# One wide attention product per window in place of eight narrow ones, and feed-forward on both sides of the candidate products

## The chip, the cores and the metric

The kernel runs on one core of one Trainium2 chip. The metric is the device time of one execution in microseconds, the median of three runs. TensorE is PE in the profile (its weight loads PEld), VectorE is DVE, ScalarE is ACT, GpSimd is POOL, SyncE is SP. One execution was taken by the hardware profiler; L426 is line 426 of the kernel before.

## The reference

The input x has 64 sequences of 128 time steps with 512 features. Three parts follow one another:

```
xz, xr, xh = seq @ W_z, seq @ W_r, seq @ W          # 512 x 512 each
z = sigmoid(xz_t + h @ U_z + vz)
r = sigmoid(xr_t + h @ U_r + vr)
hh = tanh(xh_t + r * h @ U + vh)                    # the candidate
h = (1 - z) * h + z * hh                            # 128 steps, one behind another
x = x + cumsum(h @ W_attn.T + bias)                 # in blocks of 512, here each row of h by itself
y = (x * ys) @ weight * d                           # "cond"
r = sigmoid(mix(y, mu_r) @ W_r.T)                   # "gate"
k = square(relu(mix(y, mu_k) @ W_k.T))              # "key"
x = x + r * (k @ W_v.T)                             # "value"
```

`mix` blends a time step with the one before it. The recurrence is the serial part: each step needs the state of the step before. Everything else can be done for many steps at a time. The weights of the attention product as they come to the kernel already hold the cumulative sum.

## The kernel before

Features lie on the 128 partitions (4 tiles of 128), and time x batch on the free axis. The 128 steps are cut into 16 windows of 8 steps; a window has 8 x 64 = 512 columns. All products are split into a high and a low part, which makes three matmuls of each. A product of the recurrence is 4 x 4 x 3 = 48 matmuls of 128 x 64 in f16 (`step_product`, L433, here called narrow). A product of a whole window is 48 matmuls of 128 x 512 (`passes`, L426 to L428, here called wide), 12 for each of the four output tiles m, which lie in the four PSUM banks `ps0` to `ps3`.

**PE** runs one written order. In window g it does the 8 steps of the recurrence for g and, between them, the feed-forward of window g - 1: hproj (the hidden projection of window g), cond, key, gate, value, and at the end rproj and zproj, the reset and update projections of window g + 1. One step (`step_products`) is four narrow products in a row: reset (`ps_r`), update (`ps_z`), attention of the step before (`ps_last`, `attend`) and candidate (`ps_c`). The reset product needs the state, high part first, low part for its last 16 matmuls (the third of three passes). The candidate product needs r*h in the same two parts. The attention product of window 0 alone is wide (`first_attn`), since window 0 keeps all its states in `first_states`; from window 1 on the state has one place, `now_parts`.

**DVE** has its own written order. For a step: `reset` adds the reset projection (L1219), waits for ACT's sigmoid and multiplies it with the state (L1228 writes the high part, L1232 the low one); `update` adds (L1219); `new_state` adds (L1219), waits for ACT's tanh, multiplies with the update gate (L1247), adds POOL's kept part into the high part (L1250) and the full state (L1251), and subtracts for the low part (L1263). `take_attended` (L1273) adds the attention product of a step into `att`, where the residual was loaded. Between them stand the window's operations on 512 columns: `style` (L1333; in window 1 L1326 and L1328), `take_cond`, `mix`, `take_value` (L1357), `take_proj` (L1282) and the splits into a low part (`split_lo`, L1307; for weights, in window 1, L1409).

**ACT** does the sigmoids (L812), tanh (L822) and the high parts, **POOL** `keep` (L1161, L1163), the squares (L1144), the low part of the squared key (L1153) and the residual addition (L1149). **SP** issues all DMAs: the six streamed weights are reloaded, 512 KB at a time, into three homes as their places come free. ACT, DVE, POOL and SP loop over windows; PE's program is written out for all 15.

```
def step_products(g, s):
    reset_update(g, s)
    if s > 0:
        attend(g, s - 1)
...
    candidate(g, s)
```

The wide blocks between the steps of window g were: behind step 0 hproj and cond 0, 1 (72 matmuls); then cond 2, 3; key 0, 1; key 2, 3 (24 each); gate 0, 1, 2; gate 3 and value 0, 1 (36 each); value 2, 3 (24); and behind step 7 rproj and zproj (96).

Of the kernel before, what the change touches and what calls it, by code (L numbers as in the profile page):

```python
# [46 lines left out]
def gru_ffn_kernel(nc, x, weights, small, bias_row, out):  # L47
    ctx = ExitStack()
    with ctx:
# [20 lines left out]
        now_parts = sb("now_parts", [P, 2, KT, B], F16)  # L70
        att = sb("att", [P, KT, N])
        first_states = att.rearrange("p k n -> p (k n)").bitcast(F16).rearrange("p (c k n) -> p c k n", c=2, k=KT)
# [10 lines left out]
        cond_sq = stages[0]  # L83

# [94 lines left out]
        def attended(g, s):  # L179

            return STEPS * (g - 1) + s + 1

# [84 lines left out]
        def _(sp):  # L267
# [3 lines left out]
            def load_res(g, m):  # L271
                sp.dma_start(x2[:, m], x[g][:, m]).then_inc(res_in[m], 16)

            def load_att(g, m):
                if isinstance(g, int) and g == 1:
                    sp.wait_ge(acc["attn"], KT)
                else:
                    sp.wait_ge(xs_done, tiles(g - 1, m))
                    sp.wait_ge(x2_done, tiles(g - 1, m))
                sp.dma_start(att[:, m], x[g][:, m]).then_inc(att_in[m], 16)  # L280

            def store_out(q, m):
                sp.wait_ge(out_ready, tiles(q, m))
                sp.dma_start(out[q][:, m], x2[:, m]).then_inc(out_stored[m], 16)
# [37 lines left out]

            def window(g, first=False):
                q = g - 1
                for m in range(KT):
                    load_att(g, m)
                if first:
                    load_weight("value")
                    store_split("gate")
                else:  # L330
                    for j in range(KT):
                        sp.wait_ge(acc["cond"], tiles(q, j))
                        load_split("gate", HOME["gate"], j)
                    for j in range(KT - 1):
                        sp.wait_ge(key_used, (KT - 1) * q + j + 1)
                        load_split("value", HOME["value"], j)
                    sp.wait_ge(acc["key"], tiles(q, KT - 1))
                    load_split("value", HOME["value"], KT - 1)

                def next_r(j):  # L340
                    sp.wait_ge(acc["gate"], tiles(q, j))
                    load_split("w_r", HOME["w_r"], j)

                def next_x(j):
# [1432 lines left out]
```

## Time and profile before

| | |
|---|---|
| median of 3 runs | 2020.42 us (2018.18 to 2024.34) |
| the profiled execution | 2020.19 us |
| its span on the core | 2018.2 us |
| granted clock of PE, share | 0.998 (the level of 2.4 GHz) |
| PE busy | 1986.7 us, 98% |
| DVE, ACT, POOL busy | 1278.5, 567.9, 476.6 us |
| instructions | 67589, of them 29952 matmuls |

A busy PE is not PE at its peak, since matmuls are pipelined and their ends are modelled. What a stretch costs is therefore read start to start.

### The profile page before, as it was taken

To read this page: it belongs to the slowest core of one execution; us is meant where nothing else is said; L and a number is where in the kernel's file an instruction comes from. 1 tells how busy PE (TensorE), PEld (TensorE's weight loads), DVE (VectorE), ACT (ScalarE), POOL (GpSimd) and SP (SyncE) were. 2 spreads that over 40 slices of the span, in tenths; PEclk is the share of its full clock that TensorE was granted. 3 is DMA by queue.
4 is the path that set the end of the run, shared out by engine and by line. 5 is a ranking of instruction groups with operands and counts; after the bars stand their busy time and mean duration, and the time that the engine had idled before them with its cause. 6 is when DMAs were issued, how large, how long until landed. Compare 5 with 4: busy or idle time off the path is not lost.

```text
span 2018.2 us, 67589 instructions
## 1 busy us (share of the span) xinstructions
PE 1986.7 (98%) x29952; PEld 1748.7 (87%) x29952; DVE 1278.5 (63%) x2285; ACT 567.9 (28%) x1120; POOL 476.6 (24%) x454
## 2 busy tenths in 40 slices
PE   8999999999999999999999999999999999999999
PEld 8878888888888888888888888888888888888888
DVE  5777666565665757656666566656656566575765
ACT  3234133131321313223132231313313132131324
POOL 0112313122140321403214032231312214032142
PEclk9999999999999999999999999999999999999999
DMA  7222634435344352443434444253443534435332
GB/s 295 106 106 75 227 110 127 147 108 164 99 137 137 111 163 93 141 135 126 139 106 140 132 128 140 94 165 109 127 147 100 167 110 136 140 107 166 129 108 83
DMA packets 82763, 266.30 MB, mean 132 GB/s; under 512 B 9297, under 2 KB 10449, under 8 KB 80082
## 3 DMA queue, kind: packets, MB, share of 16 engines
q1 hardware_dynamic: 82514, 262.32, 40.3%
q8 instruction: 236, 3.87, 0.8%
q14 instruction: 13, 0.11, 0.0%
HBM read 232.93 MB, written 29.36 MB: 130 GB/s over the span
## 4 chain that ended last, share of the span: by engine, by line
PE 89%; DVE 7%; issue 2%; ACT 1%; DMA 0%; DVEq 0%; SPq 0%; ACTq 0%
PE ps L426 20%; PE ps L428 19%; PE ps L427 19%; PE ps_c L433 8%; PE ps_r L433 8%; PE ps_z L433 7%; PE ps_last L433 7%; DVE x_parts L1307 1%; DVE work L1219 1%; DVE yy L1357 0%; DVE rh_parts L1228 0%; DVE work L1247 0%; ACT work L812 0%; PE ps_z L717 0%; ACT work L822 0%
## 5 line engine op out<-in xcount | busy, mean ns | idle before, releaser
L426 PE MATMUL ps<-x_parts,home 128*128 128x512 f32 (+1 forms) x1088 | 418.8, 385 | 3.0 <-issue 2.9
L428 PE MATMUL ps<-x_parts,home 128*128 128x512 f32 (+1 forms) x1088 | 411.6, 378 | 0.0
L427 PE MATMUL ps<-x_parts,home 128*128 128x512 f32 (+1 forms) x1088 | 410.9, 378 | 0.0
L1161 POOL TENSOR_TENSOR work<-work 128x256 f32<-128x256 f32 x127 | 105.3, 829 | 1255.5 <-ACT work L812 1255.5
L812 ACT ACTIVATE work<-work 128x256 f32<-128x256 f32 x254 | 105.8, 417 | 867.8 <-DVE work L1219 867.8
L426 PEld LDWEIGHTS ps<-x_parts,home 128*128 128x128 f32 x1088 | 206.0, 189 | 38.9 <-issue 3.8
L428 PEld LDWEIGHTS ps<-x_parts,home 128*128 128x128 f32 x1088 | 205.7, 189 | 38.8
L427 PEld LDWEIGHTS ps<-x_parts,home 128*128 128x128 f32 x1088 | 206.2, 189 | 35.9
L433 PE MATMUL ps_c<-rh_parts,w_u_h 128*128 128x64 f16 x6096 | 202.5, 193 | 11.2 <-issue 10.1
L433 PEld LDWEIGHTS ps_c<-rh_parts,w_u_h 128*128 128x128 f16 x6096 | 187.7, 98 | 15.5 <-issue 12.1
L433 PEld LDWEIGHTS ps_r<-now_parts,w_u_r 128*128 128x128 f16 x5712 | 173.2, 98 | 31.1 <-issue 31.1
L426 PE MATMUL ps<-a_parts,home 128*128 128x512 f32 (+1 forms) x512 | 199.4, 389 | 0.4 <-DVE yy L1555 0.3
L428 PE MATMUL ps<-a_parts,home 128*128 128x512 f32 (+1 forms) x512 | 196.2, 383 | 0.0
L427 PE MATMUL ps<-a_parts,home 128*128 128x512 f32 (+1 forms) x512 | 195.8, 382 | 0.0
L1219 DVE SCALAR_TENSOR_TENSOR work<-ps_r,unscale,rproj 128x256 f32<-128x256 f32 x127 | 61.1, 481 | 199.8 <-PE ps_r L433 199.8
L433 PE MATMUL ps_last<-now_parts,w_attn 128*128 128x64 f16 x5760 | 187.7, 193 | 0.0
L433 PE MATMUL ps_r<-now_parts,w_u_r 128*128 128x64 f16 x5712 | 187.3, 193 | 0.0
L433 PE MATMUL ps_z<-now_parts,w_u_z 128*128 128x64 f16 x5712 | 186.1, 193 | 0.0
L433 PEld LDWEIGHTS ps_last<-now_parts,w_attn 128*128 128x128 f16 x5760 | 176.3, 98 | 0.0
L433 PEld LDWEIGHTS ps_z<-now_parts,w_u_z 128*128 128x128 f16 x5712 | 174.8, 98 | 0.0
L1247 DVE TENSOR_TENSOR work<-work 128x256 f32<-128x256 f32 x127 | 75.2, 592 | 83.2 <-ACT work L822 83.2
L1307 DVE TENSOR_TENSOR x_parts<-raw,x_parts 128x512 fp32r<-128x512 f32 x124 | 118.7, 978 | 4.5 <-ACT x_parts L881 4.5
(150 smaller groups left out, 2903.0 us busy)
## 6 DMA issues: line engine op xcount, KB each, us to landing
home<-kept_cond SPq DMA_DIRECT2D x60, 512.0 KB, 4.7
home<-kept_key SPq DMA_DIRECT2D x60, 512.0 KB, 4.7
home<-kept_gate SPq DMA_DIRECT2D x60, 512.0 KB, 3.9
home<-kept_value SPq DMA_DIRECT2D x60, 512.0 KB, 3.8
home<-kept_w_r SPq DMA_DIRECT2D x56, 512.0 KB, 4.3
home<-kept_w_z SPq DMA_DIRECT2D x56, 512.0 KB, 4.7
raw<-x SPq DMA_DIRECT2D x64, 256.0 KB, 4.0
att<-x SPq DMA_DIRECT2D x60, 256.0 KB, 3.4
```

Source lines behind the costliest of these rows:

```text
L426: pe.matmul(ps_tile, w(0, k, m), data[:, 0, k], start=first, stop=False, **group)
L427: pe.matmul(ps_tile, w(0, k, m), data[:, 1, k], start=False, stop=False, **group)
L428: return pe.matmul(ps_tile, w(1, k, m), data[:, 0, k], start=False, stop=last, **group)
L433: return pe.matmul(ps_step[:, m], wt[w][:, wp, k, m * P:(m + 1) * P], data[:, dp, k], start=first, stop=last, skip_group_check=True)
L812: act.activation(buf, buf, ACT.Sigmoid).then_inc(done, 1)
L1161: pool.tensor_tensor(kept, zg, state, ALU.mult).then_inc(zh_done, 1)
L1219: dve.scalar_tensor_tensor(dst, ps_step, unscale[:, i:i + 1], at_step(proj, s), ALU.mult, ALU.add)\
L1247: dve.tensor_tensor(hc, hc, zg, ALU.mult).then_inc(zc_done, 1)
L1307: dve.tensor_tensor(dst[:, 1, m], src[:, m], dst[:, 0, m].bitcast(F32), ALU.subtract).then_inc(done, 1)
```

## The change

The state of all eight steps of a window is now kept in `hist`, so that the attention product of windows 0 to 14 is done once per window, 48 wide matmuls in f16 (`attn`), between the update and the candidate product of step 0 of the next window. ACT takes it out of PSUM (`take_attn`), and DVE adds the residual, which is loaded into `x2` a window ahead (`load_res`), in `style`. Only window 15 keeps the eight narrow products (`attend`). In the other seven steps of windows 1 to 14, where `step_products` had four narrow products in a row, PE now does reset and update, then a block of feed-forward, then the candidate, then another block. `key`, `gate` and `value` take a range of their parts for it. The orders of DVE, ACT and POOL are rewritten for windows 1 to 14; the last window keeps nearly its old ones.

```diff
+        hist = sb("hist", [P, 2, KT, N], F16)
...
+            def attn(q):
+                for m in range(KT):
+                    pe.wait_ge(taken["zproj"], tiles(q + 1, m))
+                    by_rows("attn", lambda wp, k, n: wt["attn"][:, wp, k, n * P:(n + 1) * P], hist, m, range(KT))
...
+            def window(g, first=False):
...
+                reset_update(g, 0)
+                ready("attn")
+                attn(q)
+                candidate(g, 0)
+                hidden_proj(g)
+                ready("cond")
+                cond(q, 0, every, first=first)
+                cond(q, 1, front, first=first)
+                reset_update(g, 1)
+                cond(q, 1, back, first=first)
+                cond(q, 2, front, first=first)
+                candidate(g, 1)
+                cond(q, 2, back, first=first)
+                cond(q, 3, every, first=first)
+                reset_update(g, 2)
+                ready("key")
+                key(q, 0, every, first)
+                candidate(g, 2)
+                key(q, 1, every, first)
+                key(q, 2, front, first)
+                reset_update(g, 3)
+                key(q, 2, back, first)
+                key(q, 3, front, first)
+                candidate(g, 3)
+                key(q, 3, back, first)
+                ready("gate")
+                gate(q, 0, every, first=first)
+                reset_update(g, 4)
+                gate(q, 1, every, first=first)
+                candidate(g, 4)
+                gate(q, 2, every, first=first)
+                gate(q, 3, front, first=first)
+                reset_update(g, 5)
+                gate(q, 3, back, first=first)
+                ready("value")
+                value(q, 0, front, first)
+                candidate(g, 5)
+                value(q, 0, back, first)
+                value(q, 1, every, first)
+                reset_update(g, 6)
+                value(q, 2, every, first)
+                candidate(g, 6)
+                value(q, 3, every, first)
+                reset_update(g, 7)
+                reset_proj(g + 1, every)
+                candidate(g, 7)
+                update_proj(g + 1, every)
...
+            def take_attn(q, m, first=False):
...
+                    act.wait_ge(out_ready, tiles(q - 1, m))
+                act.wait_ge(acc["attn"], tiles(q, m))
...
+            def style(q, m):
+
+                dve.wait_ge(taken["attn"], tiles(q, m))
+                dve.wait_ge(res_in[m], 16 * (q + 1))
+                dve.tensor_tensor(x2[:, m], x2[:, m], y_now[:, m], ALU.add).then_inc(x2_done, 1)
+                dve.wait_ge(x2_done, tiles(q, m))
+                dve.tensor_tensor(by_time(y_now[:, m]), by_time(x2[:, m]), over_time(ys[:, m]), ALU.mult)\
+                    .then_inc(xs_done, 1)
...
             def window(g):
+                q = g - 1
+                keep(g, 0)
+                keep(g, 1)
+                keep(g, 2)
+                keep(g, 3)
+                for m in range(KT):
+                    square(q, m)
+                lo_kact(q, 0)
+                lo_kact(q, 1)
+                keep(g, 4)
+                lo_kact(q, 2)
+                lo_kact(q, 3)
+                keep(g, 5)
+                residual(q, 0)
+                residual(q, 1)
+                keep(g, 6)
+                residual(q, 2)
+                residual(q, 3)
+                keep(g, 7)
...
+                for j in range(KT):
+                    sp.wait_ge(acc["rproj"], tiles(g + 1, j))
+                    load_split("cond", HOME["cond"], j)
+                for m in range(KT):
+                    load_res(g, m)
```

In window 1, where the last weights are split, DVE now splits the first two gate tiles before step 3's reset chain, the other two before its `new_state`, and the value tiles between `new_state` of step 4 and `reset` of step 5.

The places of the change as the built program has them. First PE, step 6 of window 2, before (`now_parts` and `rh_parts` are the state and r*h, `w_attn` the attention weights):

```order
L433 MATMUL ps_r<-now_parts,w_u_r 128x64 x48
L433 MATMUL ps_z<-now_parts,w_u_z 128x64 x48
L433 MATMUL ps_last<-now_parts,w_attn 128x64 x48
L433 MATMUL ps_c<-rh_parts,w_u_h 128x64 x48
L426 MATMUL ps<-a_parts,home 128x512
L427 MATMUL ps<-a_parts,home 128x512
L428 MATMUL ps<-a_parts,home 128x512
...
L433 MATMUL ps_r<-now_parts,w_u_r 128x64 x48
```

and now, the same step (L400 is the narrow matmul, L393 to L395 the wide ones; `hist` is the state):

```order
L400 MATMUL ps_r<-hist,w_u_r 128x64 x48
L400 MATMUL ps_z<-hist,w_u_z 128x64 x48
L393 MATMUL ps<-a_parts,home 128x512
L394 MATMUL ps<-a_parts,home 128x512
L395 MATMUL ps<-a_parts,home 128x512
...
L400 MATMUL ps_c<-rh_parts,w_u_h 128x64 x48
...
L400 MATMUL ps_r<-hist,w_u_r 128x64 x48
```

The narrow run of 192 matmuls became one of 96 and one of 48, with 12 wide ones (value tile 2) between them.

Second DVE, step 6 of a steady window, from the splits of the next x to the low part of the new state, before:

```order
L1307 TENSOR_TENSOR x_parts<-raw,x_parts 128x512
L1306 REGISTER_ALU
L1307 TENSOR_TENSOR x_parts<-raw,x_parts 128x512
L1219 SCALAR_TENSOR_TENSOR work<-ps_c,unscale,hproj 128x256
L1246 REGISTER_ALU
L1247 TENSOR_TENSOR work<-work 128x256
L1250 SCALAR_TENSOR_TENSOR now_parts<-work 128x256
L1251 SCALAR_TENSOR_TENSOR work<-work 128x256
L1263 TENSOR_TENSOR now_parts<-work,now_parts 128x256
L1357 TENSOR_TENSOR yy<-yy,ps 128x512
```

and now (L1297 is the addition, L1325 the multiply with the gate, L1328 the high part, L1335 the low part, L1412 `take_value`, L1368 a split):

```order
L1368 TENSOR_TENSOR x_parts<-raw,x_parts 128x512
L1367 REGISTER_ALU
L1368 TENSOR_TENSOR x_parts<-raw,x_parts 128x512
L1297 SCALAR_TENSOR_TENSOR work<-ps_c,unscale,hproj 128x256
L1412 TENSOR_TENSOR yy<-yy,ps 128x512
L1324 REGISTER_ALU
L1325 TENSOR_TENSOR work<-work 128x256
L1328 SCALAR_TENSOR_TENSOR hist<-work 128x4x64
L1329 SCALAR_TENSOR_TENSOR work<-work 128x256
L1335 TENSOR_TENSOR hist<-work,hist 128x4x64
```

`take_value` of tile 2 moved from behind the low part to between the addition and the multiply, and `take_attended` (L1273) is gone.

## Rows read from the trace of the kernel before

**Rows 1.** The page: busy time, and the chain that ended last

```profile
PE 1986.7 (98%) x29952; PEld 1748.7 (87%) x29952; DVE 1278.5 (63%) x2285; ACT 567.9 (28%) x1120; POOL 476.6 (24%) x454
...
PE 89%; DVE 7%; issue 2%; ACT 1%; DMA 0%; DVEq 0%; SPq 0%; ACTq 0%
```

**Rows 2.** Timeline of PE, step 3 of window 7: start, duration, instructions

```profile
918.76 1.57 PE L433 MATMUL ps_r<-now_parts,w_u_r 128*128 128x64 f16 x48
...
922.97 1.56 PE L433 MATMUL ps_c<-rh_parts,w_u_h 128*128 128x64 f16 x48
924.37 0.47 PE L426 MATMUL ps<-b_parts,home 128*128 128x512 f32 x1
...
929.94 1.22 PE L433 MATMUL ps_r<-now_parts,w_u_r 128*128 128x64 f16 x36
```

**Rows 3.** Timeline of PE, window 1, step 0, to step 1

```profile
128.55 0.38 PE L426 MATMUL ps<-att,w_attn 128*128 128x512 f16 x1
...
138.91 1.56 PE L433 MATMUL ps_c<-rh_parts,w_u_h 128*128 128x64 f16 x48
140.31 0.47 PE L426 MATMUL ps<-x_parts,home 128*128 128x512 f32 x1
...
156.76 1.43 PE L433 MATMUL ps_r<-now_parts,w_u_r 128*128 128x64 f16 x43
```

**Rows 4.** Timeline of PE: first product of windows 1, 2, 5, 6, 15

```profile
125.74 0.93 PE L433 MATMUL ps_r<-att,w_u_r 128*128 128x64 f16 x26
...
257.80 0.87 PE L433 MATMUL ps_r<-now_parts,w_u_r 128*128 128x64 f16 x24
...
628.79 0.87 PE L433 MATMUL ps_r<-now_parts,w_u_r 128*128 128x64 f16 x24
...
751.08 0.90 PE L433 MATMUL ps_r<-now_parts,w_u_r 128*128 128x64 f16 x25
...
1863.52 0.84 PE L433 MATMUL ps_r<-now_parts,w_u_r 128*128 128x64 f16 x23
```

**Rows 5.** Timeline of PE: two candidate products with a pause

```profile
964.75 0.35 PE L433 MATMUL ps_c<-rh_parts,w_u_h 128*128 128x64 f16 x6 [1.07 <-issue]
...
1059.59 0.81 PE L433 MATMUL ps_c<-rh_parts,w_u_h 128*128 128x64 f16 x22
1061.65 0.52 PE L433 MATMUL ps_c<-rh_parts,w_u_h 128*128 128x64 f16 x12 [1.25 <-issue]
```

**Rows 6.** The page's DMA queues: that of the instructions

```profile
q8 instruction: 236, 3.87, 0.8%
```

**Rows 7.** Timeline of DVE and PE, step 7 of window 2

```profile
356.31 0.42 DVE L1228 TENSOR_TENSOR rh_parts<-work 128x256 f16<-128x256 f32 x1 [0.48 <-ACT work L812]
...
356.79 0.38 PE L433 MATMUL ps_c<-rh_parts,w_u_h 128*128 128x64 f16 x7
```

**Rows 8.** Timeline of DVE and POOL, step 7 of window 7

```profile
976.29 0.48 DVE L1219 SCALAR_TENSOR_TENSOR work<-ps_c,unscale,hproj 128x256 f32<-128x256 f32 x1 [0.45 <-PE ps_c L433]
977.26 1.19 DVE L1247 TENSOR_TENSOR work<-work 128x256 f32<-128x256 f32 x1 [0.48 <-ACT work L822]
978.48 0.42 DVE L1250 SCALAR_TENSOR_TENSOR now_parts<-work 128x256 f16<-128x256 f32 x1
...
970.08 1.66 POOL L1149 TENSOR_TENSOR x<-x,yy 128x512 f32<-128x512 f32 x1 [2.28 <-DVE yy L1357]
```

**Rows 9.** Timeline of DVE, step 4 of window 7, beside POOL

```profile
935.77 0.47 DVE L1219 SCALAR_TENSOR_TENSOR work<-ps_c,unscale,hproj 128x256 f32<-128x256 f32 x1
...
938.25 1.15 DVE L1250 SCALAR_TENSOR_TENSOR now_parts<-work 128x256 f16<-128x256 f32 x1
...
940.68 1.33 DVE L1263 TENSOR_TENSOR now_parts<-work,now_parts 128x256 f16<-128x256 f32 x1
```

**Rows 10.** Timeline of DVE, window 1: a style; the value split

```profile
134.21 0.69 DVE L1326 TENSOR_TENSOR x<-x,yy 128x512 f32<-128x512 f32 x1
...
202.21 4.68 DVE L1409 TENSOR_TENSOR home<-stage_c,home 128x512 fp32r<-128x512 f32 x4
```

More of the change, by code:

```diff
@@ L921, in window @@
                     low_done(act, "key")
+                hi_xk(q, 0)
+                update_gate(g, 1)
+                prev_key(q, 1)
+                tanh(g, 1)
+                hi_xk(q, 1)
+                prev_gate(q, 0)
+                prev_key(q, 2)
+                reset_gate(g, 2)
+                hi_xk(q, 2)
+                prev_key(q, 3)
+                update_gate(g, 2)
+                prev_gate(q, 1)
+                hi_xk(q, 3)
+                hi_xr(q, 0)
+                if first:
+                    act.wait_ge(acc["cond"], tiles(q, KT - 1))
+                    act.wait_ge(split_stored["cond"], 16)
+                    hi_weight("gate", range(0, 2))
@@ new lines, in window @@
+                tanh(g, 2)
+                prev_gate(q, 2)
+                hi_xr(q, 1)
+                prev_gate(q, 3)
+                if first:
+                    hi_weight("gate", range(2, KT))
+                reset_gate(g, 3)
+                hi_xr(q, 2)
+                update_gate(g, 3)
+                hi_xr(q, 3)
+                relu(q, 0)
+                relu(q, 1)
+                tanh(g, 3)
+                keep_last(q)
+                relu(q, 2)
+                relu(q, 3)
@@ new lines, in window @@
+                reset_gate(g, 4)
+                hi_kact(q, 0)
+                hi_kact(q, 1)
+                update_gate(g, 4)
+                take_gate(q, 0)
+                if first:
+                    act.wait_ge(acc["key"], tiles(q, KT - 1))
+                    act.wait_ge(split_stored["key"], 16)
+                    hi_weight("value")
+                tanh(g, 4)
+                hi_kact(q, 2)
+                hi_kact(q, 3)
+                take_gate(q, 1)
+                reset_gate(g, 5)
@@ L937, in window @@
                 hi_xr(q, 0)
-                if first:
-                    act.wait_ge(acc["cond"], tiles(q, KT - 1))
-                    act.wait_ge(split_stored["cond"], 16)
-                    hi_weight("gate", range(0, 2))
                 reset_gate(g, 3)
@@ L948, in window @@
                 hi_xr(q, 3)
-                if first:
-                    hi_weight("gate", range(2, KT))
                 keep_last(q)
@@ L1461, in window @@
                 mix_gate(q, 1)
-                if first:
-                    lo_weight("gate", range(0, 2))
                 reset(g, 3)
@@ L1472, in window @@
                 lo_xr(q, 2)
-                if first:
-                    lo_weight("gate", range(2, KT))
                 reset(g, 4)
```

486 lines of the change are left out of this document (248 added, 238 removed).

## The prediction

> **What bounds the kernel now.** I read the page first: PE is busy 98% of the span, DVE 63%, POOL 24%, and PE holds 89% of the chain that ended last [rows 1]. So only two things count: how long PE needs for its stream, and where the stream pauses. Hence the timeline of PE, start to start. A narrow product (48 matmuls, 64 columns) takes 1.40 us, a step's four follow one another without a hole (three from 918.76 to 922.97, the fourth to 924.37), and the 24 matmuls of feed-forward behind them last until 929.94, 5.57 us [rows 2]. The attention product of window 0 is already 512 wide: 48 matmuls from 128.55 to 138.91, 10.36 us. The 72 matmuls behind it last from 140.31 to 156.76, 16.45 us [rows 3].
>
> The pauses: from the first product of window 2 (257.80) to that of window 15 (1863.52) are 13 windows, 1605.72 us; the window from 628.79 to 751.08 is 122.29 us [rows 4]. Thirteen of those would be 1589.8, so 15.9 us are pauses that the short window lacks. What are they? In step 4 of window 8, PE pauses behind the 22nd matmul of the candidate product, 166 narrow matmuls into the run, and is released by "issue", not by an engine; the gap beyond the modelled end is 1.25 us. Windows 4 and 12 pause behind the same matmul for about half of that, and at 963 the same happens behind 186 narrow matmuls for 1.07 us [rows 5]. There are 28 such pauses in windows 1 to 15, all in a candidate product or directly behind it. Operands can't be the reason: there DVE waits for PE. A pause tied to a place in the program that comes back every four windows looks like instructions arriving late; q8 (instruction) carries 236 packets and 3.87 MB, 16 KB each [rows 6]. None of the 28 lies in the first three products (144 matmuls) of a run. Two instructions per 29 ns is the fastest that PE ever eats its program.
>
> A second, small pause is real waiting: in step 7 DVE's two splits of 2.37 us (with a POOL addition beside them) push the reset chain back, its half of r*h ends at 356.73, and the candidate product starts at 356.79, 0.20 late [rows 7]. It is in the short window too, so it comes on top: 13 x 0.20 = 2.6. Window 1 has 1.0 more (132.06 us from 125.74 to 257.80, against 31 narrow products, the wide one, 336 wide matmuls and 8 seams: 43.4 + 10.36 + 76.2 + 1.0 = 131.0). Pauses in windows 1 to 14: 15.9 + 2.6 + 1.0 = 19.5 us, of which about 16.7 are of the first kind.
>
> **The change, part by part.**
> 1. Widening. 112 narrow attention products go (15 x 8 less the 8 that stay), 14 wide ones come: 112 x 1.40 - 14 x 10.36 = 156.8 - 145.0 = **-11.8 us**. All of it is PE time. The columns are equal (8 x 64 = 512); a matmul of 512 takes 10.36 / 48 = 0.216 us where eight of 64 take 8 x 0.0292 = 0.233.
> 2. More seams. The candidate product now stands alone, so seven more blocks of feed-forward per window begin and end. A seam costs what 24 and 72 matmuls have in common: (16.45 - 5.57) / 48 = 0.2267 each, 5.57 - 24 x 0.2267 = 0.13, plus 0.01 on the narrow product behind it (1.41 against 1.40) [rows 2, 3]. 98 x 0.135 = **+13.2 us**. The two nearly cancel.
> 3. Old pauses. The longest narrow run falls from 192 to 96, with 12 wide matmuls (2.85 us) or more behind it; 128 matmuls in a row then take at least 2.80 + 2.85 + 20 x 0.0292 = 6.2 us instead of 3.7. The longest pause (1.25, plus the 0.16 of modelled end) means a supply late by 1.4 on 3.7, 5.1 in all: covered. The cover of the reset chain grows from 2.80 (update and attention) to 1.40 + 2.85 = 4.25, so the 0.20 goes too. **-19.5 us**; bounds 0 and -19.5. I take the whole, since every pause lies deep in a run that no longer exists. Window 15 keeps its runs of 192.
> 4. New waits, the other half of the split: behind the candidate, the cover of the state chain shrinks from 5.57 or 8.3 us to 18 matmuls (4.21) or, in step 6, to value tile 3's 12 (2.84). Take t = 0 where the last candidate matmul of step 6 has been issued. Before (step 7, same shape): DVE adds at 976.29, the tanh returns for the multiply at 977.26 (+0.97), which takes 1.19 instead of about 0.45 because a POOL addition runs beside it, and the state's high part takes 0.42 from 978.48 [rows 8]. In the change the value tile 2 stands between addition and multiply (0.6), so: addition at 0.20 to 0.30 (the splits ahead of it run beside POOL's keep), multiply 1.25, POOL's residual of the same tile beside it from 1.35 to 3.0 (1.66 in rows 8), multiply done 2.4, high part done 3.0 to 3.3. The reset product of step 7 would start at 2.84: late by 0.2 to 0.5, and with it all that PE has queued behind it (update product, the next window's projections). I take 0.4, times 14 = **+5.6 us**; bounds 0 (no overlap) and 0.85 x 14 = 12 (both run beside POOL, 1.15 as at 938.25 [rows 9]).
> 5. Steps 3 and 4 keep 4.21 us of cover, beside POOL's squares and low parts. Before, beside the squares, addition 935.77, high part done 939.40, low part 942.01 [rows 9]: 3.6 and 6.2 us, of which 0.4 was a tanh that stood behind copies and now stands ahead. The high part is in time; the low part, needed 0.93 into the product at 5.15, mostly escapes the overlap since the squares run out. I take **+0.5**; bounds 0 and 14.
> 6. Window 1 once: the split of two gate tiles now stands ahead of step 3's addition (two of L1409, 4.68 for four [rows 10], 2.3) with 0.75 to spare, and four value tiles ahead of step 5's reset chain. **+3**, bounds 0 and 5.
> 7. Costed at nothing: DVE loses 8 takes (of L1219's kind, 0.48 [rows 8]) and 4 mixed styles, and gains 4 additions and 4 products of 0.69 [rows 10]; ACT's four biased copies become four evictions; all lie beside the wide attention (10.4) and the hidden projection (10.9). Without that cover they would delay cond by the four additions, 2.8 us a window. On SP, the residual loads stand behind the stores and in front of the key loads, where the reset projection has ended; the update projection alone (48 x 0.227 = 10.9 us) lies between them and the window that needs them. Gate and value weights are loaded by the same waits as before.
>
> **Sum.** Profiled execution 2020.19 (span 2018.2, 2.0 around it; the median of the runs is 2020.42, so the same): 2020.2 - 11.8 + 13.2 - 19.5 + 5.6 + 0.5 + 3 = **2011.2 us**.
>
> The instruction supply is where I weigh a rule. The rows show pauses at fixed places, released by issue, beside q8's packets [rows 5, 6]. The Trainium skill ("Runtime: NRT & Kernel Launch", Instruction fetch mechanics) says that the program comes in blocks of 16 KiB, which agrees with 3.87 MB in 236 packets, and that crossing a block is mostly hidden; by that the pauses would have another cause and need not go.
>
> **Rivals.**
> A. The pauses stay. They belong to the candidate product (all lie in it or directly behind it), not to the run before it, and would follow it. For: place. Against: they always lie deep in the run, and most candidate products have none. Then 2011.2 + 16.7 = 2028, slower than before. It decides from about 15 of the 16.7 us staying. Chance 0.10. The skill's rule just named would lead here.
> B. The state chain is later than I think: DVE beside POOL costs 0.85 at step 7 and up to 0.3 at each of steps 4 and 5, another 6 to 14 us in all; 2017 to 2025, the likeliest 2019: no change. For: these ops double beside POOL [rows 9]. Against: POOL's stretches end before the low part. Chance 0.20.
> C. No new wait at all: 2011.2 - 5.6 - 0.5 - 2 = 2003. For it, only that the residual may come after the high part. Chance 0.15.
> Forecast: 0.55.
>
> **Numbers.** A measurement of this kernel can tell about 0.3%, 6 us, from no change: faster is below 2014.4, slower above 2026.5. The forecast's own spread (2006 to 2016) lies four fifths below 2014.4, C wholly, B a tenth: faster 0.63; slower is A and a corner of B: 0.12; the same 0.25. The range leaves out A, B's upper end and C's lower: 2003 to 2020.
>
> **What would show it.** The profile after: the 48 wide attention matmuls at 216 ns; a window of 122.2 us plus its waits; no pause released by issue within windows 1 to 14, one or two left in window 15; a wait of 0.2 to 0.5 us ahead of the reset product of step 7, released by DVE's high part, with POOL's residual beside it. Pauses inside candidate products would make A right; waits ahead of the reset products of steps 4 and 5, B. A cond product that waits for the split of the styled tiles would break part 7, which none of the rivals has.

## The result, and the profile after

The kernel after takes 2008.99 us (median of 5 runs, 2006.36 to 2011.8), the kernel before, run beside it, 2020.42 us. The ratio is 0.9943, with a 95% interval of 0.9926 to 0.996: 0.6% faster, where 2011.2 us (2003 to 2020) was forecast. The profiled execution is 2007.2 us (before: 2020.19), its span 2005.4 us, the granted clock 0.998.

First the page of the kernel after, as in [rows 1, 6]: busy time, the instruction queue, the chain that ended last.

```profile
PE 1984.4 (99%) x25248; PEld 1646.8 (82%) x25248; DVE 1254.5 (63%) x2229; ACT 568.9 (28%) x1120; POOL 454.5 (23%) x454
...
q8 instruction: 199, 3.26, 0.7%
...
PE 92%; DVE 6%; issue 1%; ACT 1%; DMA 0%; SPq 0%; DVEq 0%; ACTq 0%
```

PE's share of the chain went from 89% to 92%, "issue" from 2% to 1%, and the instruction packets from 236 to 199. Next, PE's timeline (start, duration, instructions) in window 1, as in [rows 3]: the first wide attention matmul, the candidate behind the 48, and hproj.

```profile
128.84 0.38 PE L393 MATMUL ps<-hist,w_attn 128*128 128x512 f16 x1
...
139.20 1.56 PE L400 MATMUL ps_c<-rh_parts,w_u_h 128*128 128x64 f16 x48
140.60 0.47 PE L393 MATMUL ps<-x_parts,home 128*128 128x512 f32 x1
```

128.84 to 139.20 is 10.36 us, the same as for window 0's own product before the change. In step 3 of window 7 the four products of [rows 2] have become two and one with 12 wide matmuls between them:

```profile
892.02 1.57 PE L400 MATMUL ps_r<-hist,w_u_r 128*128 128x64 f16 x48
893.43 1.56 PE L400 MATMUL ps_z<-hist,w_u_z 128*128 128x64 f16 x48
894.84 0.47 PE L393 MATMUL ps<-a_parts,home 128*128 128x512 f32 x1
...
897.68 1.57 PE L400 MATMUL ps_c<-rh_parts,w_u_h 128*128 128x64 f16 x48
899.10 0.47 PE L393 MATMUL ps<-a_parts,home 128*128 128x512 f32 x1
```

The first product of windows 2, 3 and 15, as in [rows 4]:

```profile
250.13 1.57 PE L400 MATMUL ps_r<-hist,w_u_r 128*128 128x64 f16 x48
...
372.57 1.57 PE L400 MATMUL ps_r<-hist,w_u_r 128*128 128x64 f16 x48
...
1841.96 1.57 PE L400 MATMUL ps_r<-hist,w_u_r 128*128 128x64 f16 x48
```

A window is now 372.57 - 250.13 = 122.44 us, and every one of the thirteen is: 1841.96 - 250.13 = 1591.83 = 13 x 122.45. Before, the thirteen took 1605.72, between 122.29 and 126.3 each. That is -13.9. Window 1 went from 132.06 to 250.13 - 126.03 = 124.10 us (-8.0), since it has seven narrow attention products less. From the first product of window 15 to the end of the span it is the other way: 154.7 us before, 163.4 now (+8.7), one wide attention product more and one narrow one less. With 0.3 ahead of window 1 that makes -12.8, the difference of the spans. What PE still waits for in windows 1 to 14 stands in its waits ("line waited for: total, times, longest") and on its timeline:

```profile
PE ps L393 <- DVE home L1474: 1.2, 1, 1.2
PE ps_r L400 <- DVE hist L1328: 0.8, 1, 0.8
```

```profile
188.18 0.50 PE L393 MATMUL ps<-x_parts,home 128*128 128x512 f32 x1 [1.24 <-DVE home L1474]
...
1877.19 0.92 PE L400 MATMUL ps_c<-rh_parts,w_u_h 128*128 128x64 f16 x26
1878.76 0.80 PE L400 MATMUL ps_c<-rh_parts,w_u_h 128*128 128x64 f16 x22 [0.64 <-issue]
```

The first is window 1's gate product, which waits once for the split of the gate weights. The last is the only pause of the old kind that is left: window 15, 170 matmuls into a run of 192. The waits view shows one wait for `hist` (in window 0). The small ones have to be read start to start, since the modelled end of a matmul hides 0.16 us and more. In step 7 of window 2 the last wide matmul starts at 345.88, and the reset product should follow 0.26 later:

```profile
343.46 0.48 DVE L1297 SCALAR_TENSOR_TENSOR work<-ps_c,unscale,hproj 128x256 f32<-128x256 f32 x1 [0.69 <-PE ps_c L400]
343.86 0.68 DVE L1412 TENSOR_TENSOR yy<-yy,ps 128x512 f32<-128x512 f32 x1
344.45 0.42 DVE L1325 TENSOR_TENSOR work<-work 128x256 f32<-128x256 f32 x1
344.90 1.40 DVE L1328 SCALAR_TENSOR_TENSOR hist<-work 128x256 f16<-128x256 f32 x1
```

```profile
344.61 1.41 POOL L1205 TENSOR_TENSOR x<-x,yy 128x512 f32<-128x512 f32 x1 [0.43 <-DVE yy L1412]
...
346.36 1.57 PE L400 MATMUL ps_r<-hist,w_u_r 128*128 128x64 f16 x48
```

It starts at 346.36, 0.23 late, and does so in all of windows 1 to 14. VectorE's high part (L1328) takes 1.40 us in place of 0.43, because POOL adds the residual of value tile 2 from 344.61 to 346.02. It ends at 346.30, and PE goes on 0.06 later.

### The profile page after: what moved, and what is told of

It reads as the page before. It is cut to its first block, busy times and chain, and to the rows that moved or that the text cites. A ratio compares the mean times of both kernels' runs of the same rounds, so it can differ in the third digit from the quotient of the medians.

```text
span 2005.4 us, 57738 instructions
## 1 busy us (share of the span) xinstructions
PE 1984.4 (99%) x25248; PEld 1646.8 (82%) x25248; DVE 1254.5 (63%) x2229; ACT 568.9 (28%) x1120; POOL 454.5 (23%) x454
## 4 chain that ended last, share of the span: by engine, by line
PE 92%; DVE 6%; issue 1%; ACT 1%; DMA 0%; SPq 0%; DVEq 0%; ACTq 0%
PE ps L393 23%; PE ps L395 22%; PE ps L394 21%; PE ps_c L400 9%; PE ps_r L400 9%; PE ps_z L400 8%; DVE hist L1328 1%; DVE work L1325 1%; PE ps_last L400 0%; DVE work L1297 0%; DVE yy L1412 0%; PE ps_z L719 0%; DVE raw L1400 0%; DVE home L1474 0%; DMA stage_ab<-raw_c_z 0%
## 5 line engine op out<-in xcount | busy, mean ns | idle before, releaser
L393 PE MATMUL ps<-x_parts,home 128*128 128x512 f32 (+1 forms) x1088 | 421.7, 388 | 1.2 <-DVE home L1474 1.2
L395 PE MATMUL ps<-x_parts,home 128*128 128x512 f32 (+1 forms) x1088 | 412.0, 379 | 0.0
L814 ACT ACTIVATE work<-work 128x256 f32<-128x256 f32 x254 | 106.0, 417 | 729.3 <-DVE work L1297 729.3
L395 PEld LDWEIGHTS ps<-x_parts,home 128*128 128x128 f32 x1088 | 205.6, 189 | 39.3
L393 PEld LDWEIGHTS ps<-x_parts,home 128*128 128x128 f32 x1088 | 206.1, 189 | 35.7 <-DVE home L1474 1.7
L400 PEld LDWEIGHTS ps_r<-hist,w_u_r 128*128 128x128 f16 x6096 | 185.0, 98 | 38.1 <-issue 29.1
L400 PEld LDWEIGHTS ps_c<-rh_parts,w_u_h 128*128 128x128 f16 x6096 | 186.4, 98 | 31.5 <-issue 27.2
L393 PE MATMUL ps<-a_parts,home 128*128 128x512 f32 (+1 forms) x512 | 204.0, 398 | 0.4 <-DVE yy L1683 0.3
L400 PE MATMUL ps_z<-hist,w_u_z 128*128 128x64 f16 x6096 | 200.0, 193 | 3.1 <-DVE w_u_z L1465 2.3
L400 PE MATMUL ps_r<-hist,w_u_r 128*128 128x64 f16 x6096 | 199.9, 193 | 3.0 <-DVE hist L1328 0.8
L400 PE MATMUL ps_c<-rh_parts,w_u_h 128*128 128x64 f16 x6096 | 200.0, 193 | 0.9 <-issue 0.6
L395 PE MATMUL ps<-a_parts,home 128*128 128x512 f32 (+1 forms) x512 | 197.0, 385 | 0.0
L400 PEld LDWEIGHTS ps_z<-hist,w_u_z 128*128 128x128 f16 x6096 | 187.7, 98 | 3.3 <-DVE w_u_z L1465 2.4
L824 ACT ACTIVATE work<-work 128x256 f32<-128x256 f32 x127 | 53.1, 418 | 429.9 <-DVE work L1297 429.9
L1297 DVE SCALAR_TENSOR_TENSOR work<-ps_c,unscale,hproj 128x256 f32<-128x256 f32 x127 | 61.1, 481 | 112.8 <-PE ps_c L400 112.3
L1400 DVE SCALAR_TENSOR_TENSOR raw<-yy,vec,raw 128x512 f32<-128x512 f32 x120 | 96.6, 806 | 40.8 <-ACT raw L847 40.8
L393 PE MATMUL ps<-b_parts,home 128*128 128x512 f32 (+1 forms) x304 | 117.5, 387 | 0.6 <-ACT zproj L1078 0.6
L1297 DVE SCALAR_TENSOR_TENSOR work<-ps_r,unscale,rproj 128x256 f32<-128x256 f32 x127 | 61.1, 481 | 90.5 <-PE ps_r L400 90.1
```

The lines of the kernel that those rows point to most:

```text
L393: pe.matmul(ps_tile, w(0, k, m), data[:, 0, k], start=first, stop=False, **group)
L395: return pe.matmul(ps_tile, w(1, k, m), data[:, 0, k], start=False, stop=last, **group)
L400: return pe.matmul(ps_step[:, m], wt[w][:, wp, k, m * P:(m + 1) * P], data[:, dp, k], start=first, stop=last, skip_group_check=True)
L814: act.activation(buf, buf, ACT.Sigmoid).then_inc(done, 1)
L824: act.activation(hc, hc, ACT.Tanh).then_inc(c_tanh, 1)
L1297: dve.scalar_tensor_tensor(dst, ps_step, unscale[:, i:i + 1], at_step(proj, s), ALU.mult, ALU.add)\
```

## The experiments

The kernel before ran beside every experiment. Its median was 2023.9, 2023.5 and 2025.0 us in the three groups of runs, so kernels are compared by their ratio to it, by those within one group, or by the length of a window in the trace (before 122.29 us at best, after 122.45).

**Attention in narrow pieces (`e1_attn_narrow`).** The kernel after, with the attention product at its new place but 64 columns wide: one run of 96 + 384 + 48 = 528 narrow matmuls.

```diff
-                    by_rows("attn", lambda wp, k, n: wt["attn"][:, wp, k, n * P:(n + 1) * P], hist, m, range(KT))
+                    for s in range(STEPS):
+                        for k in range(KT):
+                            mm = passes(at_step(ps[m][:, :].unsqueeze(1), s)[:, 0],
...
+                                        k, m, k == 0, k == KT - 1)
+                    mm.then_inc(acc["attn"], 1)
```

> Against the kernel after (2009): the attention product stays once per window and at its place, but is made of 8 x 48 matmuls of 64 columns instead of 48 of 512. With the update and the candidate product around it this is one run of 528 narrow matmuls without a wide one. Theory (PE runs out of instructions when narrow matmuls of 29.2 ns follow one another for long, whatever product they belong to): 15 x (8 x 1.40 - 10.36) = +12.6 us for the narrow form, and on top of it pauses of the kind that the trace puts down to nothing (issue), some three per window of about 0.65 us each, so +35 to +40 us in all, 2042 to 2050; the pauses lie inside the attention product and the candidate product behind it. Rival (the old pauses belonged to the candidate product behind an attention product): at most one pause per window, +12.6 to +22 us, 2021 to 2031.

2026.88 us, 1.0019 of the kernel before (1.0007 to 1.0031), so +15 us against the kernel after by the two ratios, and +17.8 against its 2009.11 us in the later runs on the same chip. The narrow form costs what it should: an undisturbed window is 123.30 us, 0.85 more (predicted 0.84). But my theory of the pauses fell. Most runs of 528 go through without any; there are seven pauses inside the attention product (1.99, 0.88, 0.95, 0.29, 0.78, 1.95 and 0.29 us, in windows 1, 3, 4, 7, 14 and twice in 15) and one of 0.94 in a later candidate, in window 15. The rival's total fits, its place does not: none of the seven is in the candidate product.

Where they fall told me what to look at. Counting PE's instructions from the first one (loads, matmuls and waits), each pause stands at the same place modulo 256 (192 to 194), and one instruction packet of q8 is 16 KB; the kernel before has 60407 instructions on PE and 236 such packets, the kernel after 50887 and 199, so 256 go to a packet. I call this place a border. Two borders are some 3.7 us apart if both lie in one narrow run. Here are such pairs, worked out from the trace's records: when the first border is crossed, its matmul in the run, how many transfers are in flight then or 0.5 us later, how long after it the next instruction fetch starts, and the pause at the second border.

```
kernel                border us   matmul  transfers  fetch starts   pause at the next
before                  304.06      64        15        +1.20        none
before                  466.93      59        10        +1.56        under 0.05
before                  354.25      65        16        +2.53        0.84
before                  999.74      61        15        +2.70        1.20
before                 1056.50      39        14        +2.93        1.42
narrow attention        754.03     144         2        +0.29        none
narrow attention        757.77     272         0        +0.28        none
narrow attention        874.65      52        12        +1.79        0.29
narrow attention        379.19      36        11        +2.34        0.88
small reloads          1050.72      39         5        +0.48        none
```

In the kernel before there are 37 such pairs whose first border lies at matmul 32 or later. In the 24 that end in a pause the fetch starts 1.58 to 2.93 us behind the first border, in the 13 that don't, 0.37 to 1.68. And where PE paused in these, it went on 2.2 to 2.6 us after the start of the fetch. Of some 30 pairs whose first border lies nearer to the start of the run, two pause, by 0.20 and 0.73 us (first border behind 29 and 26 matmuls); at the earliest ones the fetch is far ahead: for the border at 327.30, two matmuls into its run, the last fetch had started at 322.62. The count of transfers alone does not decide it: with 16 of them the fetch once started at +0.68. What the DMA engines do meanwhile is in the table by stretch (the last two numbers of a row are the DMA engines' share and GB/s); first the stretch between the two borders in window 3 of this kernel, then one in window 6:

```profile
379.20:382.90 3.70, 3.70 (x134) 3.70 (x130) 2.06 (x5) 0.83 (x2) 0.00 (x0) 1.00 0.52 157
758.00:761.60 3.60, 3.60 (x130) 3.60 (x127) 1.99 (x3) 1.62 (x3) 0.00 (x0) 1.00 0.02 5
```

0.52 busy and a pause of 0.88; 0.02 busy and none.

**Without the traffic (`e5_before_small_reloads`).** The kernel before with each weight reload cut to 8 of 128 partitions.

```diff
-                sp.dma_start(homes[home][:, j].rearrange("p c d -> p (c d)").bitcast(F32), kept_split[name][:, j])\
+                sp.dma_start(homes[home][0:8, j].rearrange("p c d -> p (c d)").bitcast(F32), kept_split[name][0:8, j])\
```

> Against the kernel before (2020): every reload of a streamed weight moves 8 of its 128 partitions instead of all (so the feed-forward works with old weights on the other 120; what is computed there is not the reference's). PE's order, its waits and its blocks of instructions stay as they are. Theory (revised after the run with the narrow attention product: a pause comes where two borders of instruction blocks lie in one narrow run, 3.7 us apart, and the fetch that starts behind the first one is held up by the transfers of a weight reload, 1.3 to 2.5 us behind the border instead of 0.3): without the reload traffic the fetch starts within about 1.2 us of each border and the issue pauses go although the runs are still 192 long: -16.7 us, so 2000 to 2006. Rival (a run of 192 is too long for the supply whatever else the DMA engines do): the pauses stay, 2018 to 2022.

2005.46 us, 0.9911 of the kernel before (0.9896 to 0.9926): -18 us. Every window from 2 to 14 now takes 122.28 to 122.30 us, the shortest of before. The same 37 pairs are there, none has a pause, and the fetch starts at most 1.19 us behind the border. The candidate product of [rows 5] that was torn at 1061.65, with the stretch between its two borders in the kernel before:

```profile
1056.50:1059.40 2.90, 2.90 (x106) 2.90 (x103) 1.82 (x4) 0.90 (x2) 0.91 (x1) 1.00 0.58 181
```

The same stretch in this kernel, and the product, now in one piece:

```profile
1050.30:1053.20 2.90, 2.90 (x106) 2.90 (x102) 1.40 (x4) 0.90 (x2) 0.48 (x1) 1.00 0.06 17
```

```profile
1053.82 1.56 PE L433 MATMUL ps_c<-rh_parts,w_u_h 128*128 128x64 f16 x48
```

So the pauses of this kernel came of two things together: two borders within one narrow run, and a reload in flight at the first of them. Together they need not be enough: 13 of the 37 pairs have no pause.

This run also shows that two of the 28 pauses that I had counted are not of this kind: 0.27 and 0.56 us in step 4 of window 1 stay, at the same matmuls. They are waits for VectorE. The first stands where the candidate product's last 16 matmuls need the low part of r*h, which took 1.07 us beside a square of POOL (in the kernel before):

```profile
194.57 1.07 DVE L1232 TENSOR_TENSOR rh_parts<-work,rh_parts 128x256 f16<-128x256 f32 x1
...
195.70 0.52 PEld L433 LDWEIGHTS ps_c<-rh_parts,w_u_h 128*128 128x128 f16 x16 [0.22 <-DVE rh_parts L1232]
```

The second stands ahead of the first gate matmul, which by the kernel's code needs the last split of `x_parts` (L1307): VectorE ends it at 195.97 + 0.67 = 196.64, and the weight load starts at 196.71, 0.07 later. With the small reloads the step from one to the other is 0.07 us again (199.12 and 199.19). The view has "issue" for this one, so the releaser is worked out from the times.

**Borders moved (`e8_before_shift`).** The kernel before with waits on a full semaphore ahead of window 1.

```diff
+            for _ in range(64):
+                pe.wait_ge(consts_done, 5)
             window(1, first=True)
```

> Against the kernel before (2020): 64 more waits on an already full semaphore on PE ahead of window 1, nothing else; every later instruction moves 64 places, or 32 narrow matmuls, against the blocks of 256. Theory: the issue pauses again stand at the same index modulo 256 (192 to 194), at places of a run between 153 and 192, but in other runs: those that stood at matmul 153 to 184 of their run are gone, those at 185 to 192 move 32 matmuls forward, and new ones come in runs whose first border was at matmul 65 to 96 and is now at 33 to 64. In all 15 to 35 of them, 10 to 22 us, total 2013 to 2026. Rival (the place in the step or its operands decide): pauses at the same matmuls as in the kernel before.

One run: 2024.8 us (before: 2023.47). The 64 waits became 32 instructions (67621 in the page against 67589), so everything moved 16 matmuls, not 32. There are 25 pauses of 0.2 us and more, 19.5 us in all, at the same place modulo 256: those at matmuls 185, 186, 188, 191 and 192 of a run are now at 169, 170, 172, 175 and 176, and new ones came at 144 and 182. The one of [rows 5] behind matmul 166 is gone. A candidate in the step that is torn here now:

```profile
1076.56 1.10 PE L433 MATMUL ps_c<-rh_parts,w_u_h 128*128 128x64 f16 x32
1078.62 0.64 PE L433 MATMUL ps_c<-rh_parts,w_u_h 128*128 128x64 f16 x16 [0.96 <-issue]
```

So the count of instructions sets the place of a pause, and neither the matmul nor its operands do. All 25 still lie in a candidate product or right at its start; that the product itself has no part in it is shown by the first experiment, whose pauses lie in the attention product.

**A block in the middle of the run (`e2_before_six`, `e6_before_six_late`).** The kernel before, attention still narrow, with six wide matmuls between update and attention: 96 + 96 in place of 192.

```diff
-            def step_products(g, s):
+            def step_products(g, s, six=None):
                 reset_update(g, s)
+                if six:
+                    six()
...
-                step_products(g, 1)
-                cond(q, 2, every, first)
+                step_products(g, 1, lambda: cond(q, 2, front, first))
+                cond(q, 2, back, first)
```

> Against the kernel before (2020): six wide matmuls of the block behind a step are done between its update and its attention product, in all eight steps of windows 2 to 14, so a run of 192 narrow matmuls becomes two of 96; nothing else moves, and the attention product stays narrow. Theory: 112 more pairs of seams at 0.135 us = +15; the issue pauses of 16.7 us go, and so does most of the 0.20 us wait ahead of the reset product of step 7 (2.6 us), so about 2016 (2012 to 2021), and no issue pause is left in windows 2 to 14. Rival (pauses stay with the candidate product): 2033 to 2036, with pauses of 0.2 to 1.4 us still at the attention or candidate product.

2069.1 us, 1.0228 (1.0205 to 1.0251). The pauses between 0.2 and 1.4 us are gone, as expected. One of 0.17 us is left, in window 12, at a border 5.0 us behind another whose fetch had started 2.87 us late: six wide matmuls between two borders do not cover the latest fetches in full. But I had overlooked that the gate product's first six matmuls come before their data:

```profile
PE ps L426 <- DVE x_parts L1330: 39.9, 15, 3.6
```

That is 2.76 us in each window (3.75 in the first), and it decides the time. The second form took the six of steps 4 and 7 from the block before:

```diff
-                key(q, 3, first)
...
-                step_products(g, 4, gate_front)
-                gate(q, 0, first, back)
+                key(q, 3, first, front)
+                step_products(g, 4, lambda: key(q, 3, first, back))
+                ready("gate")
+                gate(q, 0, first)
...
+                    value(q, 3, first, front)
+                    step_products(g, 7, lambda: value(q, 3, first, back))
```

> As the kernel with six wide matmuls ahead of the attention product, but without the two waits that it brought in (2.76 us ahead of the first gate product, 0.28 us ahead of the first matmuls of the reset projection, per window): the six of step 4 are now the last six of key 3, and the six of step 7 the last six of value 3, put off from the block before. Theory: 112 pairs of seams at 0.135 us = +15 us against the kernel before, the issue pauses of 16.7 us gone, so about 2017 (2012 to 2021). Rival (pauses stay with the product that they hit before): 2033 or more.

2023.47 us, 0.9997 (0.9988 to 1.0006). No pause by issue in windows 2 to 14; every one of them takes 123.55 us. The sum missed because another wait came, the state chain ahead of the reset product of step 7:

```profile
PE ps_r L433 <- DVE now_parts L1269: 7.6, 14, 0.5
```

Start to start it is 0.67 us, 14 times: the block behind candidate 6 is now 18 wide matmuls, 4.1 us instead of 5.5. Without it a window would be 122.88, so eight pairs of seams cost 122.88 - (122.29 - 0.20) = 0.79, 0.10 each (in the kernel after 0.14; no run shows why they differ). Splitting the run alone, with the attention product narrow, gains nothing: the seams and the new wait take back what the pauses gave.

**The second block taken back (`e4_after_unsplit`).** In five of the eight steps the block between update and candidate goes in front of the reset product.

```diff
-                reset_update(g, 4)
                 gate(q, 1, every, first=first)
+                reset_update(g, 4)
                 candidate(g, 4)
```

> Against the kernel after (2009): in steps 1, 3, 4, 5 and 6 of windows 2 to 14 (in window 1 in four of them) the feed-forward block between the update and the candidate product is done ahead of the reset product instead, so that reset, update and candidate follow one another as a run of 144 narrow matmuls. Theory: 70 seam pairs less, -9.4 us, but the candidate product now has only the update product (1.4 us) between itself and the reset product, and the chain over VectorE, ScalarE and back needs more: the candidate waits some 0.3 us for the high part and 0.7 to 0.9 us for the low part of r*h where VectorE has operations of 512 columns in between; some 3.2 us per window, +45; together 2044 (2030 to 2055). Rival (the second block only costs its seams, since the chain fits in the update product as it did before): 1999 to 2002.

2070.74 us, 1.0234 (1.0214 to 1.0254): +62 us, where I had expected +35. Waits of PE:

```profile
PE ps_c L400 <- DVE rh_parts L1313: 20.7, 28, 0.8
PE ps_r L400 <- DVE hist L1331: 18.3, 16, 1.3
PE ps_c L400 <- DVE rh_parts L1309: 3.2, 15, 0.6
```

Start to start they are 5.0 us per window: 0.25 to 0.34 for the high part of r*h in five steps, 0.80 and 1.00 for its low part in steps 4 and 6, as foreseen, 0.2 to 0.3 in two other places, and 1.37 ahead of the reset product of step 7, which I had not seen coming. VectorE's two splits for the next window stood under the block of value 2, and now stand between the candidate and its chain. In all a window is 126.65 us, 4.2 more than 122.45: the five blocks between update and candidate save 4.8 us of waiting and cost 0.6 of seams.

**The wait of step 7 (`e3_after_tv2`, `e7_after_tv2_late`).** VectorE's addition of value tile 2, which starts POOL's residual addition, goes behind the state chain.

```diff
                 candidate_pre(g, 6)
-                take_value(q, 2)
                 blend(g, 6)
+                take_value(q, 2)
                 lo_x(g + 1, 2)
```

> Against the kernel after (2009): VectorE adds the value tile 2 to the residual behind the blend of step 6 instead of ahead of it. Theory: the wait of 0.23 to 0.25 us ahead of the reset product of step 7 (14 times, 3.4 us) is what this operation of 512 columns put in front of the state chain, so it goes: 2005.5 (2004.5 to 2007). Rival: the chain is late for another reason (the operations around it run next to POOL), and the wait stays at 0.2 or more, so 2009 within 1 us.

2009.44 us, 0.9931 (0.9915 to 0.9946). The wait ahead of the reset product went, and 0.20 us came in its place ahead of the reset projection: the two splits `lo_x` now took 2.37 us, beside POOL. VectorE:

```profile
346.09 0.43 DVE L1328 SCALAR_TENSOR_TENSOR hist<-work 128x256 f16<-128x256 f32 x1
347.90 2.37 DVE L1368 TENSOR_TENSOR x_parts<-raw,x_parts 128x512 fp32r<-128x512 f32 x2
```

L1328 is back at 0.43, and the price moved to L1368. With the addition behind the splits too:

```diff
                 lo_x(g + 1, 2)
                 lo_x(g + 1, 3)
                 reset_pre(g, 7)
+                take_value(q, 2)
                 take_value(q, 3)
```

> Against the kernel after (2009): value tile 2 is added behind the two splits for the next window and behind the reset addition of step 7, next to value tile 3. In the first trial (behind the blend) the wait ahead of the reset product of step 7 went and a wait of 0.20 us for the last of those splits came in its place ahead of the reset projection. Theory: here neither is left, 14 x 0.25 = -3.5 us, so 2005.5 (2004 to 2007). Rival (the splits still land too late, since they run next to POOL): 0.1 to 0.2 us stay ahead of the reset projection, 2007 to 2009.

2005.1 us, 0.9909 (0.9894 to 0.9924), with neither wait. Once more beside the kernel after, with both on one chip:

> The kernel after, once more, as the base of the two others on this chip: 0.993 to 0.996 of the kernel before, a window period of 122.45 us, and a wait of 0.23 us ahead of the reset product of step 7 in each window.

> The kernel with value tile 2 added behind the splits, beside the kernel after on the same chip. Theory: -3.2 us (14 x 0.23), ratio of the two 0.9976 to 0.9990. Rival (the gap of 0.9909 to 0.9943 seen across two chips is real in full): -6 us or more, ratio 0.997 or less.

The kernel after: 2009.11 us, 0.9923 (0.9901 to 0.9944), with 0.23 us ahead of every step 7. The moved addition: 2005.94 us, 0.9906 (0.9885 to 0.9928). That is -3.2 us, a ratio of the medians of 0.9984, as the term says; the wider gap between the first two ratios (0.9943 and 0.9909) did not come back. For the kernel after alone the ratio was 0.9943 and then 0.9923, with intervals that overlap; no run shows whether the chip or noise moved it. The moved addition beats both kernels. Its high part in step 7, and the starts of windows 3 and 15, 12 x 122.22 us apart:

```profile
346.06 0.43 DVE L1325 TENSOR_TENSOR work<-work 128x256 f32<-128x256 f32 x1 [0.49 <-ACT work L824]
346.52 0.42 DVE L1328 SCALAR_TENSOR_TENSOR hist<-work 128x256 f16<-128x256 f32 x1
347.72 1.29 DVE L1368 TENSOR_TENSOR x_parts<-raw,x_parts 128x512 fp32r<-128x512 f32 x2
```

```profile
373.97 1.57 PE L400 MATMUL ps_r<-hist,w_u_r 128*128 128x64 f16 x48
...
1840.61 1.57 PE L400 MATMUL ps_r<-hist,w_u_r 128*128 128x64 f16 x48
```

**Narrow attention without the traffic (`e10_narrow_small`).** The first experiment with the reloads of 8 partitions.

> The kernel with the attention product in 64-column pieces (runs of 528 narrow matmuls), with weight reloads of 8 partitions instead of 128 (what the feed-forward computes from them is not the reference's). Against the kernel after on the same chip. Theory (a pause needs reload traffic at the first of two borders): no issue pause in windows 1 to 14, a window period of 123.30 us everywhere, and a total of +12.6 us (+11 to +14). Rival (runs of more than two blocks outrun the supply by themselves): pauses stay in at least five windows, +16 us or more.

2022.8 us, beside 2009.11 for the kernel after: +13.7, and 123.28 us for every window from 2 to 14, with no pause in any of them. A run of 528 is not too long for the supply. Three pauses remain, all in the attention product: 1.61 us in window 1, which the theory had free of them, and 1.02 and 0.29 us at the start of window 15.

```profile
133.92 0.19 PE L393 MATMUL ps<-hist,w_attn 128*128 128x64 f16 x1 [1.45 <-issue]
...
1862.48 0.19 PE L394 MATMUL ps<-hist,w_attn 128*128 128x64 f16 x1 [0.86 <-issue]
```

Ahead of both large ones other transfers fill the DMA engines, which this edit leaves whole: in window 1 the store of the split cond weights (2048 KB, issued at 123.85), in window 15 four loads of x (256 KB each, issued from 1855.96). The stretches behind their first borders:

```profile
128.60:132.30 3.70, 3.70 (x133) 3.70 (x130) 2.94 (x5) 1.38 (x4) 0.76 (x2) 1.00 0.87 368
1857.70:1861.40 3.70, 3.70 (x133) 3.70 (x130) 1.58 (x4) 0.87 (x3) 1.15 (x2) 1.00 0.72 239
```

The fetches started 3.09 and 2.38 us behind these borders. So it need not be a weight reload; other large transfers do it as well. The 0.29 us come one border behind the pause of 1.02, with no transfer in flight; no run shows their cause.

## Why the prediction was right, and where its steps were off

- **Widening and seams** held. Wide 10.36 us, as in the sum; taking it back costs 0.84 to 0.85 a window. The ideal window was 122.29 - 0.20 - 0.84 + 7 x 0.135 = 122.19, and 122.45 less the wait of 0.23 to 0.25 is 122.20 to 122.22 measured.
- **The old pauses** went, all of them in windows 1 to 14, so the term of -19.5 stands. The reason given for it was half of the cause. "The supply is late by 1.4 on 3.7" took the length of the run as the cause, and by it I expected three pauses in each run of 528. In fact the supply keeps up with narrow matmuls as long as no large transfer holds up the fetch: without the reloads, runs of 528 went through windows 2 to 14 without a pause. The step that failed is the one from PE's fast pace to a late supply; what was right in it is that the pauses go when 128 narrow matmuls no longer follow one another without a wide block. The step "operands can't be the reason" failed for two of the 28: 0.8 of the 19.5 us were waits for VectorE in step 4 of window 1, which the change removed too. The Trainium skill ("Runtime: NRT & Kernel Launch", Instruction fetch mechanics) calls crossing a block mostly hidden: without reload traffic that agrees in the kernel before (37 of 37 pairs), with it 24 of 37 pairs showed a pause. Rival A, to which that rule would have led, is out: none of the 16 us stayed, and with narrow attention the pauses lay in the attention product.
- **The wait of step 7** is there, at its place, with its cause. It was mis-sized: 0.4 x 14 = 5.6 predicted, 0.23 to 0.25 measured, 3.4 in all. I had POOL slow down the multiply; it was the high part alone that took 1.40, and it ended 3.07 us after t = 0, at the early end of the 3.0 to 3.3 worked out. Rival C, without a new wait, is out by these 0.23 us per window; the kernel with the addition moved, which has none, takes 2005 to 2006.
- **Steps 3 and 4**: 0.5 predicted, 0 in windows 2 to 14. In step 4 of window 2 the low part takes 1.32 us beside POOL and ends at 325.61; the reset product, started at 324.91, needs it at 325.84. Rival B is out, with 0.23 us to spare.

```profile
324.29 1.32 DVE L1335 TENSOR_TENSOR hist<-work,hist 128x256 f16<-128x256 f32 x1
...
324.91 1.57 PE L400 MATMUL ps_r<-hist,w_u_r 128*128 128x64 f16 x48
```

- **Window 1**: 3 predicted, about 1.5: the gate wait of 1.41 and 0.1 at step 4.
- Together: the sum gave -9.0 against the profiled execution before, the profile shows -13.0. The terms that were too high come to 4.2, about these 4.0 us: 2.2 step 7, 0.5 steps 3 and 4, 1.5 window 1.
- **The cover** costed at nothing (wide attention and hproj over the additions) held: no product waited there.

## What to carry to other kernels

If PE pauses with "issue" as the releaser, count its instructions modulo 256 and look at what the DMA engines did at the border before. Runs of up to 528 matmuls of 64 columns were safe by themselves here, and large transfers in flight when a block border was crossed made the next block late. Six or more wide matmuls within 128 narrow ones took the pauses away, but for one of 0.17 us. Moving the transfers instead was not tried; cutting them to a sixteenth took the pauses away, in a kernel that no longer computes the reference's output. When a serial product gets a block of its own on both sides, price the chain on each side against its new cover, and keep POOL's additions away from the two or three VectorE operations in that chain: the same instruction took 0.43 or 1.40 us here.

## What the hardware showed that was not expected

- An instruction fetch started 0.3 us after a border with idle DMA engines and up to 2.9 (3.1 to 3.4 in windows 1 and 15 of the kernels with narrow attention) with 11 to 18 transfers in flight. Where PE had paused, it resumed 2.2 to 2.6 us after the start, in three cases 2.8 to 3.0.
- A wait of 2.76 us on PE was followed in 5 of 14 windows by a stretch at half the granted clock, in which wide matmuls came every 0.43 instead of 0.227 us. The table by stretch (the third number from the right is the granted clock) of the kernel with six wide matmuls ahead, behind two waits of equal length:

```profile
578.20:581.10 2.90, 2.87 (x8) 1.98 (x9) 0.00 (x0) 1.29 (x3) 2.82 (x4) 0.50 0.00 0
834.50:837.40 2.90, 2.88 (x53) 2.43 (x54) 0.00 (x0) 1.28 (x3) 2.82 (x4) 1.00 0.03 6
```

0.50 is the level of 1.2 GHz, 1.00 that of 2.4 GHz. From the end of the wait to the 200th matmul behind it, it cost 1.3 to 1.6 us in four of them and 2.8 in the one of the first row, where the low clock lasted 6.8 us, on top of the wait. The waits of 0.2 to 1 us in windows 1 to 14 of these kernels were not followed by such a stretch.
